# Level weights in four quarters, the end of the level pass by 512 columns, and T's odd tiles scaled on ScalarE

**Profiler page.** The page is one execution under the profiler, slowest core; times in us unless marked ns, Lnnn a source line. Parts: engine busy times, 40 slices in busy tenths (PEclk is TensorE's granted clock), DMA queues, the critical chain, the costliest instruction groups (busy, mean ns, idle before and its releaser), DMA issues.

```text
span 2136.9 us, 27970 instructions
## 1 busy us (share of the span) xinstructions
PE 1820.7 (85%) x8984; PEld 878.2 (41%) x9133; DVE 1638.0 (77%) x1349; ACT 1337.7 (63%) x1419; POOL 202.8 (9%) x154
## 2 busy tenths in 40 slices
PE   2511755899999999999998799999998989997997
PEld 2511312344444444444444544444445334455443
DVE  6545137788898989998857577878776989866998
ACT  4765014788788788788534455555545877645785
POOL 0000010100010101100244000000004930000000
PEclk7555878899999999999998799999998999997999
DMA  8995024454544544544430211111002059932321
GB/s 337 406 429 176 1 95 183 166 154 148 174 152 149 175 149 151 173 148 154 156 128 0 74 47 40 49 39 49 20 21 118 0 201 429 419 129 77 113 98 69
DMA packets 70063, 309.67 MB, mean 145 GB/s; under 512 B 12902, under 2 KB 13382, under 8 KB 60246
## 3 DMA queue, kind: packets, MB, share of 16 engines
q1 hardware_dynamic: 69996, 308.78, 40.3%
HBM read 295.78 MB, written 12.98 MB: 144 GB/s over the span
## 4 chain that ended last, share of the span: by engine, by line
PE 51%; DVE 3%; ACT 2%; issue 2%; POOL 1%; ACTq 0%; DVEq 0%; POOLq 0%
PE psum L957 13%; PE psum L969 12%; PE psum L1042 8%; PE psum L906 7%; PE psum L1020 2%; PE psum L930 1%; PE psum L932 1%; PE psum L777 1%; PE psum L772 1%; PE psum L944 1%; PE psum L783 1%; DVE prod L1495 1%; PE psum L934 1%; PE psum L935 1%; PE psum L982 0%
## 5 line engine op out<-in xcount | busy, mean ns | idle before, releaser
L605 ACT ACTIVATE ss<-KR,dpt 128x1024 bf16<-128x1024 int16 x384 | 413.0, 1138 | 111.8 <-DVE pl L1332 111.1
L906 PE MATMUL psum<-ph,Tt 128*128 128x512 bf16 x1503 | 411.8, 381 | 8.3 <-DVE pl L1332 6.6
L681 ACT ACTIVATE hid<-psum,fB 128x1024 f32<-128x1024 f32 x208 | 227.3, 1112 | 184.2 <-PE psum L957 184.2
L957 PE MATMUL psum<-hTp,fW 128*128 (+1 forms) x1202 | 285.3, 383 | 11.6 <-ACT hid L681 3.8
L969 PE MATMUL psum<-hidp,fW 128*128 128x512 bf16 x1241 | 279.4, 379 | 2.3 <-DVEq L1461 1.9
L1329 DVE TENSOR_TENSOR ph<-ss,Ahi 128x3072 bf16<-128x3072 bf16 x128 | 228.2, 1783 | 59.4 <-PE psum L906 59.3
L1439 DVE TENSOR_TENSOR hidp<-hid,hidp 128x1024 bf16<-128x1024 f32 x208 | 245.5, 1222 | 26.6 <-ACT hidp L675 25.9
L906 PEld LDWEIGHTS psum<-ph,Tt 128*128 128x128 bf16 x1536 | 150.3, 98 | 190.6 <-issue 7.5
L1332 DVE TENSOR_TENSOR pl<-ss,Alo 128x3072 bf16<-128x3072 bf16 x128 | 227.7, 1779 | 0.0
L906 PE MATMUL psum<-pl,Tt 128*128 128x512 bf16 x753 | 226.1, 380 | 0.8
L957 PEld LDWEIGHTS psum<-hTp,fW 128*128 128x128 bf16 x1248 | 117.1, 98 | 169.0 <-ACT hid L681 32.1
(11 more groups left out here) (230 smaller groups left out, 2103.3 us busy)
## 6 DMA issues: line engine op xcount, KB each, us to landing
Ar<-in_adjT SPq DMA_DIRECT2D x32, 2048.0 KB, 13.2
Ab<-in_adjT SPq DMA_DIRECT2D x128, 512.0 KB, 4.2
A<-in_adjT SPq DMA_DIRECT2D x32, 2048.0 KB, 10.5
Tt<-T_d SPq DMA_DIRECT2D x128, 256.0 KB, 2.6
mB<-mk_d SPq DMA_DIRECT2D x64, 512.0 KB, 3.7
T_d<-tb SPq DMA_DIRECT2D x32, 256.0 KB, 2.0
RD<-rden_d SPq DMA_DIRECT2D x12, 512.0 KB, 6.7
fWs<-in_W SPq DMA_DIRECT2D x2, 2304.0 KB, 15.8
```

What stands on the lines that cost most here:

```text
L605: last = nc.scalar.activation(ss[s % 2][:, h, :], KR[:, h, rb * RB:(rb + 1) * RB], ACT.Sigmoid, scale=STEP, bias=dpt[:, ds(t * HEADS + h, 1)])
L681: nc.scalar.activation(hid[j % HB][:, :], flat[:, j % 2 * CW:j % 2 * CW + CW], func, bias=fB1[:, j:j + 1]).then_inc(act_done[k], 1)
L906: last = nc.tensor.matmul(psum[:, 2 * h + q, :], Tt[s % AS][:, h, w, :], mv[:, q * CH:(q + 1) * CH], start=fresh and k == 0, stop=False, s ...
L957: last = nc.tensor.matmul(psum[:, j % 2 * 2 + b, :], fW[0][x][:, j * P:(j + 1) * P], hTp[y][:, ds(q * CW + b * CH, CH)], start=(w == 0), s ...
```

**Timings so far.**

| what | value |
|---|---|
| median of three runs | 2136.78 us |
| profiled execution | 2138.74 us, span 2136.9 us |
| PE busy | 1820.7 us (85%) |
| DVE busy | 1638.0 us (77%) |
| ACT busy | 1337.7 us (63%) |
| POOL busy | 202.8 us (9%) |
| mean granted TensorE clock | 0.912 |
| DMA | 309.67 MB, mean 145 GB/s |

**Computes.**

```python
def _gat_head(h, node_adj, edge_adj, W, a):
    hW = h @ W
    hp = (node_adj > 0).astype(hW.dtype) @ hW
    hm = (node_adj < 0).astype(hW.dtype) @ hW
    e_plus = leaky_relu(concatenate([hp, hm], axis=1) @ a, ALPHA)[:, 0]
    e_minus = leaky_relu(concatenate([hm, hp], axis=1) @ a, ALPHA)[:, 0]
    att = where(edge_adj > 0, e_plus[None, :], NEG_INF)
    att = where(edge_adj < 0, e_minus[None, :], att)
    att = softmax(att, axis=1)          # over the columns j of row i
    return att * edge_adj @ hW          # three heads, summed, / 3
```

**Patch.** The level weights are formed in four quarters of eight tiles, each announced by itself, and the products of a quarter wait for it alone; the zero products come before them. The setting of `acc6` to zero goes to GpSimd. GpSimd also splits `gw` and a separate copy of h (`hT2`), loaded before the pass. The class, its remainder and `wm4` are computed inside the group's loop. The end of the pass goes bank by bank over four buffers. In T's loop the even tiles are scaled on VectorE (now with a plain multiplication), the odd ones on ScalarE, one instruction per head and one for h. The tiles' places in SBUF change to make room.

```diff
 sync
+            sp.wait_ge(frac_ok, 1)
+            sp.dma_start(hT2[:, :], hT_d).then_inc(th_in, 16)
+            sp.dma_start(gw[:, :], a["gatW"]).then_inc(th_in, 16)
...
+            sp.wait_ge(th_lo, 2)
             sp.wait_ge(lv_all, groups)
             sp.dma_start(hT[:, :], hT_d).then_inc(th_in, 16)
-            sp.dma_start(gw[:, :], a["gatW"]).then_inc(th_in, 16)
 gpsimd
+            pool.memset(acc6[:, :], 0.0).then_inc(range_g, 1)
+            pool.wait_ge(th_in, 32)
+            pool.wait_ge(lv_w, NT // QT)
+            pool.tensor_copy(gwb[0][:, :], gw[:, :]).then_inc(th_hi, 1)
             pool.wait_ge(th_hi, 1)
             pool.tensor_tensor(gwb[1][:, :], gw[:, :], gwb[0][:, :], ALU.subtract).then_inc(th_lo, 1)
+            pool.tensor_copy(hTs[0][:, :], hT2[:, :]).then_inc(th_hi, 1)
             pool.wait_ge(th_hi, 2)
-            pool.tensor_tensor(hTs[1][:, :], hT[:, :], hTs[0][:, :], ALU.subtract).then_inc(th_lo, 1)
+            pool.tensor_tensor(hTs[1][:, :], hT2[:, :], hTs[0][:, :], ALU.subtract).then_inc(th_lo, 1)
 scalar
-                nc.scalar.activation(lsum[:, 0:N // 2], flat[:, 0:N // 2], ACT.Copy).then_inc(lv_copied, 1)
+                for q in range(NC):
+                    if q >= 4:
+                        act.wait_ge(lv_sel, NC * g + q - 3)
+                    nc.scalar.activation(lsr[q % 4][:, :], psum[:, q, :], ACT.Copy).then_inc(lv_copied, 1)
...
-            nc.scalar.activation(gwb[0][:, :], gw[:, :], ACT.Copy).then_inc(th_hi, 1)
-            nc.scalar.activation(hTs[0][:, :], hT[:, :], ACT.Copy).then_inc(th_hi, 1)
...
+                    def scaled(s):
+                        t = TS * i + s
+                        act.wait_ge(t_ps, sg * NT + t + 1)
+                        act.wait_ge(t_lo, sg * NT + t + 1)
+                        for h in range(HEADS + 1):
+                            last = nc.scalar.activation(
+                                tf[s][:, h, :], psum[:, s, h * P:(h + 1) * P], ACT.Copy,
+                                scale=wm4[:, ds(sg * NT + t, 1), h:h + 1].rearrange("p o h -> p (o h)"))
+                        last.then_inc(t_mul_a, 1)
+                    for s in range(0, TS, 2):
+                        scaled(s + 1)
+                        high(s, t_mul_d)
+                        high(s + 1, t_mul_a)
 tensor
-                pe.wait_ge(lv_w, g + 1)
...
                 for t in range(NT):
+                    if t % QT == 0:
+                        pe.wait_ge(lv_w, 4 * g + t // QT + 1)
...
                 for q in range(NC):
+                    pe.wait_ge(lv_ind, 24 * g + (3 * q + 2 if q else 3))
+                    nc.tensor.matmul(psum[0:6, q, :], selC[:, :], lir[q % 4][:, :], start=True, stop=False)
+                    nc.tensor.matmul(psum[0:6, q, :], selD, lsr[q % 4][:, :], start=False,
+                                     stop=True).then_inc(lv_sel, 1)
-            pe.wait_ge(kr_ok, 1)
+            pe.wait_ge(lv_ind, 24 * groups + 1)
...
             pe.wait_ge(th_lo, 2)
+            pe.wait_ge(th_in, 48)
 vector
-            c.link(V.memset(acc6[:, :], 0.0))
...
+                bounded(0)
+                for k in range(NT // QT):
+                    if k + 1 < NT // QT:
+                        bounded(k + 1)
+                    weighted(k)
...
+                def cleaned(q):
+                    dve.wait_ge(lv_copied, NC * g + q + 1)
+                    V.tensor_scalar(lir[q % 4][:, :], lsr[q % 4][:, :], CLEAN, None, ALU.is_lt).then_inc(lv_ind, 1)
+                    V.scalar_tensor_tensor(out=lsr[q % 4][:, :], in0=lsr[q % 4][:, :], scalar=CLEAN,
+                                           in1=lsr[q % 4][:, :], op0=ALU.is_lt, op1=ALU.mult).then_inc(lv_ind, 1)
+                def gathered(q):
+                    c_q = slice(q * CH, (q + 1) * CH)
+                    dve.wait_ge(lv_sel, NC * g + q + 1)
+                    V.tensor_tensor(acc6[:, c_q], acc6[:, c_q], psum[0:6, q, :], ALU.add).then_inc(lv_ind, 1)
+                cleaned(0)
+                for q in range(1, NC):
+                    cleaned(q)
+                    gathered(q - 1)
+                gathered(NC - 1)
...
-                    V.scalar_tensor_tensor(
-                        out=tf[s][:, :, :], in0=psum[:, s, :].rearrange("p (h f) -> p h f", f=P),
-                        scalar=sgn[:, ds(sg, 1)],
...
+                    V.tensor_tensor(
+                        tf[s][:, :, :], psum[:, s, :].rearrange("p (h f) -> p h f", f=P),
+                        wm4[:, ds(sg * NT + t, 1), :].rearrange("p o h -> p (o h)").unsqueeze(2)
+                        .to_broadcast([P, HEADS + 1, P]), ALU.mult).then_inc(t_mul_d, 1)
```

More of the change, by code:

```diff
@@ L31 @@
 TPB = RB // P
+QT = 8
 LEVEL = 64
@@ L135, in build @@
         f6 = sb("f6", [P, 2, NT * HEADS], F32, 150)
[L136 to L139, removed]
+        lvU = sb("lvU", [P, QT * HEADS, KL], F32, 144)
+        lvW = sb("lvW", [P, QT * HEADS, KL], F32, 146)
+        lvE = [sb(f"lvE{i}", [P, QT * HEADS, KL], F32, 148 + 2 * i) for i in range(2)]
+        lvP = [sb(f"lvP{i}", [P, QT * HEADS, KL], F32, 152 + 2 * i) for i in range(2)]
+        rem = sb("rem", [P, 2 * NT * HEADS], F32, 200.75)
         lw = sb("lw", [P, NT, P], BF16, 176)
-        lsum = sb("lsum", [P, N], F32, 144)
-        lind = sb("lind", [P, N], BF16, 160)
+        lsr = [sb(f"lsr{i}", [P, CH], F32, 144 + 2 * i) for i in range(4)]
+        lir = [sb(f"lir{i}", [P, CH], BF16, 152 + i) for i in range(4)]
         acc6 = sb("acc6", [6, N], F32, 184)
@@ L145, in build @@
         den96 = sb("den96", [96, P], F32, 152)
[L146 to L153, removed]
+        pow2 = sb("pow2", [P, 2 * NT * HEADS], BF16, 159)
+        cls = sb("cls", [P, 2 * NT * HEADS], F32, 200)
+        wm4 = sb("wm4", [P, 2 * NT, HEADS + 1], F32, 200.75)
+        hT2 = sb("hT2", [P, N], F32, 128)
+        gw = sb("gw", [P, HEADS * P], F32, 156)
+        gwb = [sb(f"gwb{i}", [P, HEADS * P], BF16, 157.5 + .75 * i) for i in range(2)]
+        hTs = [sb(f"hTs{i}", [P, N], BF16, 160 + 8 * i) for i in range(2)]
         tf = [sb(f"tf{i}", [P, HEADS + 1, P], F32, 124 + 2 * i) for i in range(TS)]
-        tb = [sb(f"tb{i}", [P, HEADS + 1, 2, P], BF16, 172 + 2 * i) for i in range(TS)]
+        tb = [sb(f"tb{i}", [P, HEADS + 1, 2, P], BF16, 132 + 2 * i) for i in range(TS)]
         Ab = [sb(f"Ab{i}", [P, RB], F32, 4 * i) for i in range(AS)]
@@ L251, in build @@
         th_in, th_hi, th_lo = S("th_in", "th_hi", "th_lo")
-        t_ps, t_mul, t_hi, t_lo = S("t_ps", "t_mul", "t_hi", "t_lo")
+        t_ps, t_mul_d, t_mul_a, t_hi, t_lo = S("t_ps", "t_mul_d", "t_mul_a", "t_hi", "t_lo")
         t_out = S(*[f"t_out{s}" for s in range(TS)])
@@ L313, in _ @@
             with sp.If(nsign == 2):
+                sp.wait_ge(th_lo, 2)
                 with sp.Fori(0, groups) as g:
                     with sp.Fori(0, NT) as t:
-                        sp.wait_ge(ly_w, g + 1)
+                        sp.wait_ge(ly_w, 4 * g + 4)
                         sp.wait_ge(ly_mask, g * NT + t + 1)
                         sp.dma_start(Ar[0][:, :], adj[ds(t * P, P), :]).then_inc(ly_in, 16)
+            sp.wait_ge(th_lo, 2)
             sp.wait_ge(lv_all, groups)
             sp.dma_start(hT[:, :], hT_d).then_inc(th_in, 16)
-            sp.dma_start(gw[:, :], a["gatW"]).then_inc(th_in, 16)
             sp.wait_ge(kr_ok, 1)
@@ L572, in _, with exponent @@
             with act.Fori(0, groups) as g:
-                act.wait_ge(lv_cap, g + 1)
-                nc.scalar.activation(lvE[:, :, :], lvE[:, :, :], ACT.Exp, scale=LEVEL * LN2).then_inc(lv_exp, 1)
+                def exponent(sign_cap, sign_exp):
+                    for k in range(NT // QT):
+                        act.wait_ge(sign_cap, 4 * g + k + 1)
+                        nc.scalar.activation(lvE[k % 2][:, :, :], lvE[k % 2][:, :, :], ACT.Exp,
+                                             scale=LEVEL * LN2).then_inc(sign_exp, 1)
@@ L575, in _ @@
+                exponent(lv_cap, lv_exp)
+                act.wait_ge(frac_ok, g + 2)
+                nc.scalar.activation(pow2[:, :], rem[:, :], ACT.Exp, scale=LEVEL * LN2).then_inc(wm_ok, 1)
                 with act.If(nsign == 2):
-                    act.wait_ge(ly_cap, g + 1)
-                    nc.scalar.activation(lvE[:, :, :], lvE[:, :, :], ACT.Exp, scale=LEVEL * LN2).then_inc(ly_exp, 1)
+                    exponent(ly_cap, ly_exp)
                 act.wait_ge(lv_all, g + 1)
-                nc.scalar.activation(lsum[:, 0:N // 2], flat[:, 0:N // 2], ACT.Copy).then_inc(lv_copied, 1)
@@ L582, in _ @@
-            act.wait_ge(frac_ok, 2)
-            nc.scalar.activation(pow2[:, :], rem[:, :], ACT.Exp, scale=LEVEL * LN2).then_inc(wm_ok, 1)
-            act.wait_ge(th_in, 32)
-            nc.scalar.activation(gwb[0][:, :], gw[:, :], ACT.Copy).then_inc(th_hi, 1)
-            nc.scalar.activation(hTs[0][:, :], hT[:, :], ACT.Copy).then_inc(th_hi, 1)
+                for q in range(NC):
+                    if q >= 4:
```

(114 more changed lines are left out.)

**After the run.** The kernel now needs 1.2% less time.

The changed kernel takes 2109.92 us (median of four runs, 2109.38 to 2112.67) against 2135.71 us in the same session; the ratio is 0.9882 with a 95% interval of 0.9865 to 0.9899. That is 25.8 us less, about 1.2%. It is outside the range that was given (2086 to 2106). The profiled execution has a span of 2108.0 us.

What follows compares the result with a forecast made beforehand. One unfilled chain through the engines was taken to bound the changed stretch, with VectorE setting T's loop's pace. Savings of 14.5 + 10 + 15.4 + 2 = 42 us gave 2095 us, between 2086 and 2106.

Steps and rivals of the forecast that it cites:

- four mechanisms: Savings claimed from level weights to T's loop: start 14.5 us, end of the pass 10, split of h 15.4, T's loop 2.
- the term for T's loop: Loop scaling T's tiles: even tiles on VectorE, odd on ScalarE, claimed to make it 2 us shorter.
- Behind T nothing changes: After T's loop: the rest of the kernel was claimed to keep its time.
- A pair of tiles: In T's loop: ScalarE's four parts of 0.3 us and two 0.63 copies, about 2.4 us a pair against 2.52.
- The start: From first level step to first matmul on keep: weights in quarters, zero products earlier, memset moved; about 14.5 us saved.
- slow matmuls: At the start: about 1.7 us of the saving lost to slow-clock matmuls, since TensorE idles just before.
- The first quarter's weights: At the start: a quarter of 504 elements ready after 6.5 us, instead of 15.9 us for the whole set.
- The term that was mis-sized most: At the start: the 3.47 us memset moves to GpSimd, counted among what goes from the path.
- The end of the pass: Behind the pass: VectorE's 0.4 + 0.7 + 0.7 us per chunk, 8 times 1.6 plus filling, 14.2 us instead of 24.2.
- The split of h: Before T: split done on GpSimd during the 55 us pass; first T scaling 2.4 us after acc instead of 17.8, saving 15.4.
- The load of `hT`: Before T: issued at the pass's end, it has about 14 us and may just suffice.
- The way to slower: Chunks don't overlap (4.5 us each, 36 us) and T's pairs take 4.2 us, +27 us; ends near 2146 us. Slower: chance 0.01.

**Why the prediction was wrong.**

The time was forecast at 2095 us, 42 us less than before; it fell by 25.8 us (by 28.9 in the profiled execution, of which 2.5 lie ahead of the change). The direction and three of four mechanisms were right; the term for T's loop had the wrong sign. Forecast and profile differ by 15.6 us (42 against 28.9 less 2.5): 13.0 of them in T's loop (2 us shorter was forecast, it was 11.0 longer), 2.7 at the start, and 0.1 or 0.2 in the rest.

**Main cause of the outcome.** The kernel is faster because the chain from the level weights to the first tile of T, which no other work filled, shrank by 37.3 us (14.3 - 2.5 + 9.9 + 15.6). It is not faster still because T's loop, which forms, scales and writes 32 tiles to DRAM, grew by 11.0 us, and 8.6 us of that is one transfer: the 3 MB load of KR (the classes of all rows, spread over 128 partitions), issued 1.5 us ahead of the first write of T in the same queue. The first write landed 10.3 us after its issue, against a median of 2.1, and the compute engines stood nearly still for 9 us. With KR's load cut into twelve pieces between T's writes, the same bytes, the loop took 43.7 us instead of 52.3, and the kernel's ratio to before went from 0.9882 to 0.9834.

**The step that failed: "T's loop ... 2 us. Behind T nothing changes."** The loop was costed by the busy times of the engines, as if what surrounds it stayed put. In the trace of the kernel before, KR's load was issued at 313.28 us and the first write of T at 328.41 us. The same prediction took 15.4 us out of just that interval. The same trace shows the load alone at 393 GB/s, from 314 to 322 us, so that it needs 8 us and the collision could have been worked out before. The forecast weighed the engines and left the queue of transfers out.

The Trainium skill, "DMA: Bandwidth & Descriptors", section "Two DMAs through the same engine are not ordered", states that within one queue of one DMA engine descriptors start in order. The trace agrees as far as it goes: a write of 256 KB, issued 1.5 us behind 3 MB, landed after 10.3 us instead of 2.1, and with the large load in pieces no wait was over 1.2 us.

**A pair of tiles, forecast at about 2.4 us instead of 2.52.** The forecast's own terms (four parts of 0.3 us and two copies of 0.63) add up to 2.46, which makes 1 us for the loop and not 2. At the full granted clock a pair took 2.38 us. But in a good part of the loop the clock was the lower one (granted 0.50, which is 1.2 GHz, from 301 to 307 us and again from 331 on, 0.58 and 0.73 on average in stretches between), and there a pair took 3.00 us. With all tiles scaled on VectorE and KR's load left whole, a tile took 1.20 us, at the lower clock too, so that two take as long as a pair at the full clock and 0.6 us less at the lower; that loop was 3.3 us shorter though the hole was still in it. So by the traces the help of ScalarE was a loss in the kernel as changed, and not the forecast gain of 2 us (the intervals of the times just touch). Whether it is one with KR's load in pieces stays open: there the loop was 1.7 us shorter with its help, and the times do not separate the two. The clock fell in the 9 us hole (0.50 from 295 us on, TensorE's last product having ended at 292.4), but it was low with KR's load in pieces as well (0.50 from 319.4 to 325.4 us), without such a hole; why, the runs do not show.

**The start, forecast at 14.5 us with 1.7 already taken off for slow matmuls.** This was to come from weights in quarters, zero products ahead of them, and the memset of `acc6` on GpSimd. It brought 11.8: 14.3 up to the first product, less 2.5 for the pass, which is longer because its first quarter took 16.39 us instead of 13.97 at the lower clock (granted 0.50 up to 216 us). The first quarter's weights took 6.6 us (204.86 to 211.48), forecast 6.5. (The forecast counts seven passes of VectorE over the whole set; the trace has eight, and its 15.9 us for them is right.) The term that was mis-sized most is the memset of 3.47 us: moved to GpSimd it did not leave the path. It ran from 199.96 to 203.46 us, and VectorE's copy of 21 elements, started meanwhile, took 3.00 us instead of 0.18. With the memset put behind the level weights the copy took 0.18 us and the stretch was 2.8 us shorter.

**The end of the pass, forecast at 14.2 us instead of 24.2.** It took 14.5; the estimate by chunk of 0.4 + 0.7 + 0.7 us, 1.6 with overlap, was right (1.54 measured between two additions). **The split of h, forecast to free 15.4 us,** freed 15.6. The load of `hT`, which the prediction thought might be just too late, was not: it was issued 14.8 us before TensorE began T, and landed after 7.8.

**The way to slower** that was named, chunks of 4.5 us and pairs of 4.2 us without any overlap, did not occur. The collision in the queue was not named at all.

**What to carry to other kernels.**

When a change removes a wait, list every transfer that ran inside it, with its size, and ask what it now runs into; a transfer that was free is often free only because of the wait. A large load that is needed late belongs between small writes that free buffers, in pieces, as shown here; putting it behind them all was not tried. An operation moved to an idle engine is off the path only if it does not hold up the engine it came from: start it where a delay of that engine costs nothing.

**What the runs showed of the hardware that was not expected.**

- A memset on GpSimd of 6 x 4096 float32 (3.50 us) stops a float32 copy on VectorE: 3.00 us instead of 0.18, ending 0.05 us after the memset. With the memset moved away it was 0.18 again, and there the memset (3.61 us) held up another operation of VectorE, a tensor-scalar on 128 x 192 float32 that took 3.53 us instead of 0.44. Not every operation is held up: two on one element per partition ran beside the first memset in their usual 0.15 us. The Trainium skill, "SBUF — State Buffer", section "SBUF: two separate sides", describes one port pair that VectorE's fast modes and GpSimd take in turn for a whole instruction. By that rule a copy in such a mode waits to the memset's end, and the trace agrees; that the copy runs in one, no run shows. Here the operation of GpSimd is a memset, which reads nothing.
- An activation of 128 x 128 with a scale from memory takes 0.367 us (median of 64), but four in a row occupy 1.14 us, 0.285 each; the sum of the busy times of single ones overstates them.
- A rate-limited loop can slow down in a new place when it is made faster: with KR's load in pieces the loop with a tile each 1.2 us (all on VectorE) waited 19.1 us for its writes, the one with every second tile scaled on ScalarE 5.0.
